# Expert layer: the choice of experts for four batches at once, in a loop of twelve batches a turn

**Profile.** How to read it: one execution, slowest core, us unless ns; L and a number is a source line. 1 busy time by engine, 2 the same in 40 slices (tenths; PEclk the granted TensorE clock), 3 DMA queues, 4 the chain that set the end, 5 groups by cost and what they waited for, 6 DMA issues and landing times. The chain is left out here.

```text
span 5306.0 us, 136801 instructions
## 1 busy us (share of the span) xinstructions
PE 4855.2 (92%) x38491; PEld 3612.4 (68%) x38491; DVE 3951.8 (74%) x9069; ACT 3789.0 (71%) x8406; POOL 3409.5 (64%) x6639
## 2 busy tenths in 40 slices
PE   4999999999999999999999999996988998988998
PEld 3676676666676776776766776764766776666766
DVE  4776676676676676666666766765999999999998
ACT  2777677776776776776776776774777777777777
POOL 5555555554564555555555555554888888888888
PEclk9999999999999999999999999997999999999999
DMA  3666666666666666666666666664111111111111
GB/s 77 159 168 153 158 170 152 161 165 155 158 158 157 163 159 156 165 161 156 165 157 158 159 163 156 163 164 119 64 63 64 63 62 67 62 66 63 66 65 60
DMA packets 342833, 678.97 MB, mean 128 GB/s; under 512 B 70124, under 2 KB 109288, under 8 KB 342056
## 3 DMA queue, kind: packets, MB, share of 16 engines
q1 hardware_dynamic: 334256, 668.28, 49.7%
q10 hardware_dynamic: 7800, 2.01, 0.2%
HBM read 172.57 MB, written 108.53 MB: 53 GB/s over the span
## 5 line engine op out<-in xcount | busy, mean ns | idle before, releaser
L685 DVE TENSOR_REDUCE neg_max<-ps_s 128x4 f32<-128x1024 f32 x975 | 1190.2, 1221 | 583.2 <-PE ps_s L385 563.5
L530 ACT ACTIVATE prob<-ps_t 128x1024 f32<-128x1024 f32 x972 | 996.1, 1025 | 513.1 <-PE ps_t L401 480.1
L1285 ACT ACTIVATE scaled<-ps_y,gate 128x128 f32<-128x128 f32 x3072 | 876.2, 377 | 348.8 <-PE ps_y L1228 313.8
L422 PE MATMUL ps_o<-prob,v_sb 128*32 128x256 f32 x7776 | 1027.8, 385 | 15.9 <-ACT prob L530 15.8
L1404 DVE SCALAR_TENSOR_TENSOR part<-ps_y,gate,part 128x128 f32<-128x128 f32 x2304 | 798.0, 346 | 47.5
L401 PE MATMUL ps_t<-st 97*128 97x256 f32 x3888 | 669.2, 295 | 63.6 <-DMA st<-max_rows 62.4
L385 PE MATMUL ps_s<-st 96*128 96x256 f32 x3900 | 665.6, 293 | 47.5 <-issue 26.6
L1228 PE MATMUL ps_y<-e_hi,t_hi 128*128 128x512 f32 x1536 | 540.1, 433 | 160.9 <-DVE part L1404 158.0
L401 PEld LDWEIGHTS ps_t<-st 97*128 97x128 f32 x3888 | 543.9, 190 | 209.9 <-DMA st<-max_rows 117.3
L422 PE MATMUL ps_r<-prob,ones 128*32 128x256 f32 x5184 | 685.2, 385 | 0.0
L667 DVE SCALAR_TENSOR_TENSOR nat<-ps_w,qk_bias,nat 128x512 fp32r<-128x512 f32 x492 | 366.6, 745 | 366.2 <-ACT nat L569 366.2
(11 more groups left out here) (174 smaller groups left out, 11496.5 us busy)
## 6 DMA issues: line engine op xcount, KB each, us to landing
st<-nat SPq DMA_DIRECT2D x1312, 192.0 KB, 4.0
st<-nat SPq DMA_DIRECT2D x1312, 96.0 KB, 3.2
t_in<-mixed SPq DMA_DIRECT2D x101, 512.0 KB, 3.7
out_dram<-t_out SPq DMA_DIRECT2D x192, 256.0 KB, 2.0
y<-in_x_dram SPq DMA_DIRECT2D x152, 256.0 KB, 2.8
acc<-in_x_dram SPq DMA_DIRECT2D x148, 256.0 KB, 3.1
mixed<-acc SPq DMA_DIRECT2D x111, 256.0 KB, 2.6
mixed<-acc SPq DMA_DIRECT2D x185, 128.0 KB, 2.4
```

What stands on the lines that cost most here:

```text
L422: mm = pe.matmul(bank[first:first + HD, cols], left, prob[:, h, half * SEQ:(half + 1) * SEQ], start=(half == 0), stop=(half == 1), tile_po ...
L530: act.activation(prob[:, 2 * pair:2 * pair + 2, :].rearrange("p h s -> p (h s)"), ps_t[:], ACT.Exp, scale=SCALE).then_inc(exp_done, 1)
L685: dve.tensor_reduce(neg_max[:, k % 2, 4 * pair:4 * pair + 4], ps_s[:].rearrange("p (a t) -> p a t", a=4), AX.X, ALU.max, negate=True).then ...
L1285: last = act.activation(scaled[:, p, slot % 2, e - ON_DVE, :], ps_y[y][1][:, (e - ON_DVE) * D:(e - ON_DVE + 1) * D], ACT.Copy, scale=gate[ ...
```

**Old kernel.**

| What | Value |
|---|---|
| profiled execution, time / span | 5307.83 us / 5306.0 us |
| expert tiles run from | 3704 us on |
| busy in 4000 to 4500 us: VectorE / TensorE | 462.95 / 450.24 us |
| the same: GpSimd / ScalarE | 431.63 / 391.77 us |
| granted TensorE clock there | 0.98 |
| one choice for two batches, its 17 VectorE operations, sum of mean durations | 6.4 us |
| weighing one expert on VectorE (L1404), mean | 0.35 us |

**Reference program.**

```python
def _ln_t(v, eps=1e-5):
    m = jnp.mean(v, axis=-1, keepdims=True)
    s = jnp.var(v, axis=-1, keepdims=True)
    return (v - m) / jnp.sqrt(s + eps)

def _L0_ffn_ref(x, router_w, router_b, expert_w, expert_b):
    router_probs = jax.nn.softmax(x @ router_w + router_b, axis=-1)   # 8 experts
    top_p, top_i = jax.lax.top_k(router_probs, 2)
    top_p = top_p / jnp.sum(top_p, axis=-1, keepdims=True)
    expert_out = jnp.einsum('bnd,edc->bnec', x, expert_w) + expert_b
    gathered = jnp.take_along_axis(expert_out, top_i[..., None], axis=2)
    return jnp.einsum('bnk,bnkc->bnc', top_p, gathered)

t = t + _L0_ffn_ref(_ln_t(t), router_w, router_b, expert_w, expert_b)
```

**Change tried.** A choice covers four batches (32 tiles) instead of two, so its operations have 128x256 elements where they had 128x128, and there are 24 choices instead of 48. The loop is written out for 12 batches and makes 8 turns. The ring of loaded rows has 12 places, that of the transposed rows keeps 6. The leads of all jobs ahead of the choice grow by 16 slots, with the same phase within a batch; the choice itself keeps its lead of 10 slots and its two steps a slot.

```diff
-RING = 6
+RING = 12
+TURNED = 6
 MOE_TURNS = BATCHES // RING
...
-AUX_JOBS = (("turn0", 22), ("turn1", 22), ("logits", 19))
+AUX_JOBS = (("turn0", 38), ("turn1", 38), ("logits", 35))
 LEAD = dict(AUX_JOBS)
 CHOOSE_LEAD, CHOOSE_STEPS, STEPS_A_SLOT = 10, 14, 2
-TWO = 2 * TILES
+GROUP = 4
+MANY = GROUP * TILES
 GAP_LEAD = 6
-STATS_LEADS = ((35, (0, 1, 2, 3)), (34, (4, 5, 6, 7)))
-SCALES_LEAD = 33
-NORM_LEADS = ((27, (0, 1, 2)), (26, (3, 4, 5)), (25, (6, 7)))
-FIRST = -35
-LOADS_AHEAD = 5
+STATS_LEADS = ((51, (0, 1, 2, 3)), (50, (4, 5, 6, 7)))
+SCALES_LEAD = 49
+NORM_LEADS = ((43, (0, 1, 2)), (42, (3, 4, 5)), (41, (6, 7)))
+FIRST = -51
+LOADS_AHEAD = 7
...
-        t_hi = sb("t_hi", [D, RING, TILES * TILE], F32R)
-        t_lo = sb("t_lo", [D, RING, TILES * TILE], F32R)
+        t_hi = sb("t_hi", [D, TURNED, TILES * TILE], F32R)
+        t_lo = sb("t_lo", [D, TURNED, TILES * TILE], F32R)
...
-        logits = sb("logits", [TILE, TWO, E])
+        logits = sb("logits", [TILE, MANY, E])
...
-        gate = sb("gate", [TILE, RING // 2, TWO, E])
+        gate = sb("gate", [TILE, RING // GROUP, MANY, E])
...
                 def jobs(turn, slot, e):
                     for i in range(CHOOSE_STEPS // STEPS_A_SLOT):
                         b = batch_at(slot, CHOOSE_LEAD - i)
-                        if b is not None and b % 2 == 0 and e % 2 == 0:
+                        if b is not None and b % GROUP == 0 and e % 2 == 0:
                             choose(turn, b, STEPS_A_SLOT * i + e // 2)
```

More of the change, by code:

```diff
@@ L1048, in experts @@
         ident = sb("ident2", [128, 128])
-        number = sb("number", [TILE, TWO, E])
+        number = sb("number", [TILE, MANY, E])
         minus_half = sb("minus_half2", [TILE, TILES])
@@ L1053, in experts @@
         t_scale = sb("t_scale", [TILE, 2, 2, TILES])
-        logits = sb("logits", [TILE, TWO, E])
[L1055 to L1059, removed]
-        gate = sb("gate", [TILE, RING // 2, TWO, E])
+        logits = sb("logits", [TILE, MANY, E])
+        top = sb("top", [TILE, TOP, MANY])
+        top_no = sb("top_no", [TILE, TOP, MANY])
+        equal = sb("equal", [TILE, MANY, E])
+        gap = sb("gap", [TILE, 4, MANY])
+        chosen = sb("chosen", [TILE, TOP, MANY, E])
+        gate = sb("gate", [TILE, RING // GROUP, MANY, E])
         ps_y = [[ctx.enter_context(nc.psum_tensor(f"ps_y{i}{j}", [TILE, 512], F32)) for j in range(2)]
@@ L1214, in logits_by_token @@
                         for tt in (t_hi, t_lo):
-                            mm = pe.matmul(ps[:, t * 2 * E:(t + 1) * 2 * E], tt[:, b % RING, cols], r_parts[:],
+                            mm = pe.matmul(ps[:, t * 2 * E:(t + 1) * 2 * E], tt[:, b % TURNED, cols], r_parts[:],
                                            start=(tt is t_hi), stop=(tt is t_lo))
@@ L1227, in expert_tile @@
                             for b in range(2):
-                                mm = pe.matmul(ps_y[y][b][:], tt[:, slot // TILES, cols],
+                                mm = pe.matmul(ps_y[y][b][:], tt[:, slot // TILES % TURNED, cols],
                                                w[:, 4 * b:4 * b + 4, :].rearrange("p e c -> p (e c)"),
@@ L1268, in upper_half @@
                     bank, ps = full(turn, b, f"turn{half}")
-                    act.activation(t_hi[:, b % RING, half * 512:(half + 1) * 512], ps[:], ACT.Copy
+                    act.activation(t_hi[:, b % TURNED, half * 512:(half + 1) * 512], ps[:], ACT.Copy
                                    ).then_inc(hi_done, 1)
                 def gap_exponential(turn, b):
-                    act.wait_ge(gap_ready, RING // 2 * turn + b // 2 + 1)
+                    act.wait_ge(gap_ready, RING // GROUP * turn + b // GROUP + 1)
                     act.activation(gap[:, 1, :], gap[:, 0, :], ACT.Exp).then_inc(gap_exp, 1)
@@ L1281, in weigh @@
                     wait(act, summed[p], before)
-                    if slot % TWO == 0:
-                        act.wait_ge(gate_step, CHOOSE_STEPS * (RING // 2 * turn + slot // TWO + 1))
+                    if slot % MANY == 0:
+                        act.wait_ge(gate_step, CHOOSE_STEPS * (RING // GROUP * turn + slot // MANY + 1))
                     for e in range(ON_DVE, E):
@@ L1286, in weigh @@
                                               ps_y[y][1][:, (e - ON_DVE) * D:(e - ON_DVE + 1) * D], ACT.Copy,
-                                              scale=gate[:, slot // TWO, slot % TWO, e:e + 1])
+                                              scale=gate[:, slot // MANY, slot % MANY, e:e + 1])
                     last.then_inc(act_read[y], 1)
@@ L1301, in jobs @@
                     b = batch_at(slot, GAP_LEAD)
-                    if b is not None and b % 2 == 0:
+                    if b is not None and b % GROUP == 0:
                         gap_exponential(turn, b)
@@ L1313, in wide @@
                 def wide(a):
-                    return a.unsqueeze(2).broadcast_to([TILE, TWO, E])
+                    return a.unsqueeze(2).broadcast_to([TILE, MANY, E])
                 def statistics(turn, b, tiles):
@@ L1328, in logits_of @@
                     dve.wait_ge(aux_full[bank], jobs + 1)
-                    if b % 2 == 0:
-                        wait(dve, gate_step, CHOOSE_STEPS * (RING // 2 * turn + b // 2))
+                    if b % GROUP == 0:
+                        wait(dve, gate_step, CHOOSE_STEPS * (RING // GROUP * turn + b // GROUP))
                     products = ps_a[bank][:, 0:TILES * 2 * E].rearrange("p (t a e) -> p t a e", t=TILES, a=2)
-                    mine = logits[:, b % 2 * TILES:(b % 2 + 1) * TILES, :]
+                    mine = logits[:, b % GROUP * TILES:(b % GROUP + 1) * TILES, :]
                     dve.tensor_copy(mine, products[:, :, 0, :]).then_inc(logits_half, 1)
@@ L1337, in choose @@
                 def choose(turn, b, step):
-                    n = RING // 2 * turn + b // 2
+                    n = RING // GROUP * turn + b // GROUP
                     if step == 0:
-                        for one in (b, b + 1):
-                            bank, jobs = aux(turn, one, "logits")
-                            dve.wait_ge(aux_free[bank], jobs + 1)
+                        bank, jobs = aux(turn, b + GROUP - 1, "logits")
+                        dve.wait_ge(aux_free[bank], jobs + 1)
                         ins = dve.tensor_reduce(top[:, 0, :], logits[:], AX.X, ALU.max)
@@ L1369, in choose @@
                         dve.wait_ge(gap_exp, n + 1)
-                        dve.tensor_tensor(gap[:, 2, :], gap[:, 1, :], ones[:, 0:TWO], ALU.add)
+                        dve.tensor_tensor(gap[:, 2, :], gap[:, 1, :], ones[:, 0:MANY], ALU.add)
                         ins = dve.tensor_tensor(chosen[:, 1, :, :], number[:], wide(top_no[:, 1, :]), ALU.is_equal)
@@ L1377, in choose @@
                     elif step == 13:
-                        ins = dve.tensor_tensor(gate[:, b // 2 % (RING // 2), :, :], chosen[:, 1, :, :], wide(gap[:, 3, :]), ALU.mult)
+                        ins = dve.tensor_tensor(gate[:, b // GROUP % (RING // GROUP), :, :], chosen[:, 1, :, :], wide(gap[:, 3, :]), ALU.mult)
                     ins.then_inc(gate_step, 1)
@@ L1384, in lower_half @@
                     cols = slice(half * 512, (half + 1) * 512)
-                    dve.tensor_tensor(t_lo[:, b % RING, cols], ps_a[bank][:], t_hi[:, b % RING, cols].bitcast(F32),
+                    dve.tensor_tensor(t_lo[:, b % TURNED, cols], ps_a[bank][:], t_hi[:, b % TURNED, cols].bitcast(F32),
                                       ALU.subtract).then_inc(aux_free[bank], 1)
@@ L1398, in weigh @@
                         wait(dve, summed[p], uses)
-                        if slot % TWO == 0:
-                            dve.wait_ge(gate_step, CHOOSE_STEPS * (RING // 2 * turn + b // 2 + 1))
+                        if slot % MANY == 0:
+                            dve.wait_ge(gate_step, CHOOSE_STEPS * (RING // GROUP * turn + b // GROUP + 1))
                     else:
@@ L1405, in weigh @@
                         out=part[:, p, t % 2, e, :], in0=ps_y[y][0][:, e * D:(e + 1) * D],
-                        scalar=gate[:, b // 2, slot % TWO, e:e + 1], in1=before, op0=ALU.mult, op1=ALU.add)
+                        scalar=gate[:, b // GROUP, slot % MANY, e:e + 1], in1=before, op0=ALU.mult, op1=ALU.add)
                     if e < ON_DVE - 1:
```

**Effect.** The edit hardly moved the run time (+0.46%).

| Kernel | Median | Ratio to the kernel before, 95% interval |
|---|---|---|
| before | 5301.45 us (5 runs) | |
| after | 5328.07 us (5 runs) | 1.0046 (1.003 to 1.0063) |

The change makes the kernel slower by 0.46%, 27 us. The forecast was 5268 us, with 5235 to 5292 us as the range.

The account below looks back on a forecast made before the run. VectorE, busy 463 of 500 us in the expert stage, was taken as the bound. Choices 24 us less, turn ends 24 us less and 16 us more ahead of the loop gave 32 us less: 5268 us, range 5235 to 5292 us.

Parts of the forecast that it names:

- The bound: In the expert stage VectorE is the bound, busy 463 of 500 us, and TensorE waits for its reads.
- the 24 us foreseen: VectorE's choice operations: net 1 us saved for four batches, times 24, so 24 us less.
- The held-up operations: In VectorE's choice, some 1.7 of 6.4 us is excess; if per operation, it halves, saving about 1.7 us per four batches.
- The loss of 0.7 us for four batches: VectorE's choice operations: 28 at 0.08 us (2.2 us) become 14 at 0.21 us (2.9 us).
- The ends of a turn: Each end of a loop turn costs VectorE about 3 us; eight turns fewer give 24 us less.
- Ahead of the loop: Two more batches prepared before the loop, 15 us more, plus about 1 us for the longer first choice.
- The load: In the loop each load is issued as far ahead of its statistics as before; no time was counted for it.
- The strongest way to the other side: Longer choice operations crowd VectorE in 7 of 32 slots, TensorE starves, its clock falls: 70 us cost, about 5340 us.

Follow-up runs that it names:

- run 5: Not a run label: verb and number in "lets VectorE run 5 tiles ahead". The kernel meant: the kernel after, LOADS_AHEAD 8, not 7; 5285.12 us.

**Why the prediction was wrong.**

**The main cause.** The kernel after takes 27 us more. With the long turn alone (twelve batches a turn, choice and leads as before) the kernel took 5287 us, 17 us less than the kernel before that ran beside it. The rest of the change costs 41 us: the trace shows 17 us ahead of the loop, from the two more batches prepared there, and 23 us in the loop, from the choice for four batches in one burst of 7 slots out of 32. Outside the burst GpSimd sets the pace at about 15.5 us a batch, whatever VectorE saves: with each load issued a batch earlier, which lets VectorE run 5 tiles ahead, the first of four batches still took 15.5 us, and with GpSimd's first addition cut to half it took 14.5 us. In the burst VectorE sets it. Before, a choice for two batches came twice as often, and each time VectorE's lead of 3 tiles over GpSimd hid a part of it: batches took 16.8 and 15.7 us, 65.0 for four. Now there is one burst over twice the elements and one lead of 3 tiles to hide it: 15.5, 15.7, 19.2 and 15.9 us, 66.3 for four. The number that shows the burst: with the choice's operations split in two halves each, VectorE was 55 us busier there and the loop 49 us longer; with half of the choice's work left out it was 46 us less busy and the loop 48 us shorter. That the loop follows VectorE's work in the burst is shown by this; that the lead explains the difference between one burst and two is argued from the leads and the times from batch to batch.

**The bound.** The step "VectorE is the bound, so I count what the change does to VectorE's row" failed. VectorE was busy 463 of 500 us, but GpSimd was busy 432 us of them, and between choices it was the slower of the two. With GpSimd's first addition cut to half the kernel before took 88 us less, but this number mixes two things: VectorE was busy 76 us less as well, since its choice operations were held up less. VectorE's work in the loop did fall, by 44 us against the long turn alone (1481 to 1437 us), more than the 24 us foreseen. The time did not follow, since the work fell as a sum and became uneven: the saving was counted over all slots, and is paid out only in those where VectorE is last.

**The held-up operations.** The step that they come per operation and so halve held: the 17 operations of a choice took 6.4 us for two batches, 12.8 for four, and take 8.6 us for four now. Above the shortest time of each operation that is 2.0 us a choice before and 2.2 us now, so 4.0 and 2.2 us for four batches. The loss of 0.7 us for four batches, foreseen from the longer operations that no longer hide between two weighings, shows in its sign: with GpSimd's first addition cut to half, where fewer operations are held up, VectorE was busy 1396 us with the choice of two and 1410 us with the choice of four, 14 us more, of which some 8 us are operations still held up. The other side was not counted: GpSimd's operations were stretched by 20 us in all, and went back when the choice's operations were split. The page "SBUF — State Buffer" of the Trainium skill, section "Who interferes with whom", says that a VectorE instruction with two SBUF inputs and a GpSimd instruction that reads SBUF exclude each other, and that the order of issue decides who is blocked. The traces of the kernel after agree: a tensor-tensor operation beside GpSimd's additions took 0.41 to 1.56 us (L1364, median 0.97), and a reduction with one input beside the same additions took 0.407 to 0.412 us in all 24 choices (L1346). As the loop grew by 23 us against the long turn alone and GpSimd's busy time by 20 us of it, the stretching looks like the cause by count. It is not the main one: split operations took it back, and the loop became 49 us longer. What it costs by itself was not measured apart from VectorE's work; the estimate from the split and the halved choice is 2 to 6 us.

**The ends of a turn.** Foreseen were 24 us for eight ends fewer. The long turn alone gained 17 us of time and 13 us of traced loop: the mechanism was right and the size too large. The profile had put 2.9 us on VectorE for each end (43.4 us for 15), and the prediction counted them as time in full.

**Ahead of the loop.** Foreseen were 16 us for two more batches and a longer first choice; measured were 17 us. This step held.

**The load.** The step "issued as far ahead of its statistics as before" holds in slots, but left out that the load's time hangs on GpSimd. VectorE's waits for loads rose from 21 to 76 us. A load is issued when GpSimd has finished an earlier batch, so it ties VectorE to 3 tiles ahead of GpSimd. With the load one batch earlier the kernel took 5285 us, 43 us less, and the lead was 5 tiles. But the choice of two with the long turn gains 35 us by the same step, down to 5252 us; so the late load is a cost that both share, and the choice of four loses with it and without it.

**The strongest way to the other side** was that longer choice operations crowd VectorE, TensorE starves and its clock falls, for about 5340 us. The granted clock was 0.98 in the loop before and after; it played no part. The time did come out on that side, by the first half of that path: VectorE was crowded in its 7 slots, and GpSimd waited for it.

Open is what the choice of four costs in time with neither GpSimd nor the load in VectorE's way: with GpSimd's first addition cut and the earlier load together the kernel after took 5229 us, above the 5217 us of the kernel before with the cut alone, but with a loop of 1508 against 1514 us. Two kernels that would part the burst from the rest were not tried: a choice of four spread over more slots, and a choice of two with the longer leads. Against the longer leads as the cause speaks that with them and half of the choice's work the loop was 25 us shorter than with the long turn alone (1563 and 1588 us), and that the batches away from the choice took the same 15.5 us.

**What to carry to other kernels.**

Work that is batched into fewer, larger pieces can be cheaper in sum and is less even. Where two engines are nearly level (here 92% and 86% busy), look at the stretch with the batched work and the stretch without it apart: what is saved where the other engine is last is worth nothing, and what is added in the burst counts in full beyond the lead that the buffers allow. And ask what caps that lead: here it was not the three pair buffers but a load queued behind a store.

**What the runs showed of the hardware.**

VectorE's wider operations lengthened GpSimd's by 20 us over the loop (1402 us against 1382, with 2116 instructions in both), and two narrow ones in place of each wide one did not (1383.5 us), though VectorE was 55 us busier: the length of one operation mattered here, not only their sum.

At the end of a turn the profile shows about 3 us in which an engine waits for nothing that it records, on VectorE in the kernel before (43.4 us for 15 ends) and on TensorE in the kernel after (18.5 us for 7). The page "Runtime: NRT & Kernel Launch" of the Trainium skill, section "Instruction fetch mechanics", says that a taken branch out of the two pages held stalls until the target is fetched; the waits in the trace stand where the loop's branch is, and no run here shows that the fetch is their cause.
